# Two graph layers in one kernel: the first attention's output projection one slot later, its sums turned behind the products with the values

**Profile.** How to read it: one execution, slowest core, us unless ns; L and a number is a source line. 1 busy time by engine, 2 the same in 40 slices (tenths; PEclk the granted TensorE clock), 3 DMA queues, 4 the chain that set the end, 5 groups by cost and what they waited for, 6 DMA issues and landing times.

```text
span 3126.7 us, 75383 instructions
## 1 busy us (share of the span) xinstructions
PE 3013.9 (96%) x27909; PEld 2052.0 (66%) x27909; DVE 2484.9 (79%) x6763; ACT 2006.7 (64%) x3709; POOL 1672.0 (53%) x1512
## 2 busy tenths in 40 slices
PE   6999999999999989999999999999999999999994
PEld 4666666666666646666666667777777777777773
DVE  6888888888888865666666668888888888888882
ACT  4666666666566665666666647777777777777773
POOL 2555555555555544444444445666666666666664
PEclk9999999999999999999999999999999999999997
DMA  5454444444444432322232234444444444444440
GB/s 176 128 143 147 140 137 135 142 130 141 133 140 133 144 94 78 72 78 78 75 75 78 72 117 135 137 137 144 142 139 142 143 141 141 137 137 137 141 126 30
DMA packets 360385, 382.56 MB, mean 122 GB/s; under 512 B 101312, under 2 KB 268864, under 8 KB 360000
## 3 DMA queue, kind: packets, MB, share of 16 engines
q1 hardware_dynamic: 358848, 376.04, 40.1%
q10 hardware_dynamic: 1152, 1.52, 0.2%
HBM read 242.16 MB, written 118.49 MB: 115 GB/s over the span
## 4 chain that ended last, share of the span: by engine, by line
PE 74%; POOL 8%; DVE 7%; issue 7%; ACT 3%; DMA 1%; SPq 0%; POOLq 0%; DVEq 0%; ACTq 0%
PE bank_down L2300 4%; PE bank_pairs L2179 4%; PE bank_score L1581 4%; PE bank_pairs L2182 3%; PE bank_down L2579 3%; PE bank_down L2580 3%; PE bank_down L2581 3%; PE bank_score L2204 3%; PE bank_pairs L2579 3%; PE bank_pairs L2193 3%; PE bank_pairs L2581 3%; PE bank_pairs L2580 3%; PE bank_proj L2164 3%; PE bank_proj L2166 3%; PE bank_proj L2165 3%
## 5 line engine op out<-in xcount | busy, mean ns | idle before, releaser
L2529 DVE TENSOR_TENSOR f_gl<-f_act,f_gh 128x512 f16<-128x512 f32 x256 | 280.4, 1096 | 238.5 <-ACT f_act L2449 238.3
L1896 ACT ACTIVATE f_gh<-bank_pairs 128x512 f32<-128x512 f32 x512 | 304.0, 594 | 243.1 <-PE bank_pairs L2182 243.0
L2108 DVE CUSTOM_DVE_ANT_0 b_junk<-bank_score,b_mask 128x256 bf16<-128x256 f32 x1024 | 390.2, 418 | 41.9 <-issue 41.3
L1414 DVE TENSOR_TENSOR a_linked<-a_prob,a_mask 128x1024 f32<-128x1024 f32 x256 | 358.3, 1400 | 0.6 <-ACT a_prob L1209 0.6
L2000 POOL TENSOR_TENSOR f_xb<-f_gh 128x512 f32<-128x512 f32 x256 | 335.5, 1310 | 36.1 <-ACT f_gh L1896 35.9
L2444 ACT ACTIVATE f_gh<-bank_pairs,s_f_b 128x512 f16<-128x512 f32 x256 | 175.4, 685 | 246.4 <-PE bank_pairs L2581 246.4
L1984 POOL TENSOR_TENSOR b_nw_root<-b_nw_var,b_minus_halves 128x2 f32<-128x2 f32 x128 | 112.4, 878 | 402.8 <-DVE b_nw_neg_mean L2049 402.8
L1209 ACT ACTIVATE a_prob<-bank_down 128x1024 f32<-128x1024 f32 x256 | 258.9, 1011 | 106.6 <-PE bank_down L1495 100.7
L1407 DVE TENSOR_REDUCE a_neg_max<-bank_pairs 128x4 f32<-128x1024 f32 x256 | 307.2, 1200 | 1.2 <-PE bank_pairs L1508 1.2
L1902 ACT ACTIVATE bank_pairs<-bank_pairs 128x512 f32<-128x512 f32 x512 | 305.7, 597 | 0.0
L2579 PE MATMUL bank_down<-s_w,f_gh 128*128 128x256 f16 x1024 | 279.1, 273 | 2.2 <-ACT a_prob L1209 1.4
(11 more groups left out here) (279 smaller groups left out, 9398.1 us busy)
## 6 DMA issues: line engine op xcount, KB each, us to landing
qk_scratch<-a_qk SPq DMA_DIRECT2D x128, 256.0 KB, 2.2
qk_scratch<-b_qk SPq DMA_DIRECT2D x128, 256.0 KB, 2.3
a_stack_a<-qk_scratch SPq DMA_DIRECT2D x192, 128.0 KB, 2.9
a_stack_b<-qk_scratch SPq DMA_DIRECT2D x192, 128.0 KB, 2.9
first_rows<-qk_scratch SPq DMA_DIRECT2D x192, 128.0 KB, 2.8
f_gl<-qk_scratch SPq DMA_DIRECT2D x192, 128.0 KB, 2.8
a_x_sb<-x_t SPq DMA_DIRECT2D x64, 256.0 KB, 2.8
a_adj_sb<-adj_t SPq DMA_DIRECT2D x64, 256.0 KB, 2.9
```

Source lines behind the costliest of these rows:

```text
L1414: nc.vector.tensor_tensor(linked[:, k], prob[:, k], mask[:, be[1] % 2].unsqueeze(1).to_broadcast([P, 2, NT * N]), ALU.mult).then_inc(link_ ...
L1896: nc.scalar.activation(prob[:, he], score_t[s].rearrange("p t n -> p (t n)"), ACT.Exp, scale=ALPHA).then_inc(exp_done, 1)
L2108: last = nc.vector.tensor_tensor_reduce(junk[:, s, it], score[s][:, it], mask[:, i, it], -1.0, 3e38, ALU.add, ALU.min, neg_max[:, i, col:c ...
L2529: nc.vector.tensor_tensor(gl[:, bu[1] % 2, f], act32[:, f % 2], gh[:, bu[1] % 2, f], ALU.subtract).then_inc(low_done, 1)
```

**Timings so far.**

- time, median of 3 runs: 3125.62 us (3124.68 to 3132.41)
- span of the profiled execution: 3126.7 us
- PE busy: 3013.9 us, 96%
- DVE busy: 2484.9 us, 79%
- ACT busy: 2006.7 us, 64%
- POOL busy: 1672.0 us, 53%
- 400 to 600 us: PE, DVE, ACT, POOL busy: 196.41, 173.68, 123.02, 106.91 of 200 us

**Task.**

```python
q = (src @ Wq + bq).reshape(Bb, Nn, h, dh).transpose(0, 2, 1, 3)
k = (src @ Wk + bk).reshape(Bb, Nn, h, dh).transpose(0, 2, 1, 3)
scores = jnp.einsum('bhid,bhjd->bhij', q, k) / np.sqrt(dh)
attn = jax.nn.softmax(scores, axis=-1)
out = jnp.zeros_like(q)
for r in range(Wv.shape[0]):
    v_r = (src @ Wv[r] + bv[r]).reshape(Bb, Nn, h, dh).transpose(0, 2, 1, 3)
    mask = (adj_matrix == r)[:, None]
    out = out + jnp.einsum('bhij,bhjd->bhid', attn * mask, v_r)
attn_out = out.transpose(0, 2, 1, 3).reshape(Bb, Nn, Dm) @ Wo + bo
x = _ln(src + attn_out, g1, beta1)
ff = jax.nn.gelu(x @ W1 + b1, approximate=False) @ W2 + b2
return _ln(x + ff, g2, beta2)
...
# the second layer: an attention of its own, a projection and a normalization
```

**Modification.** The first attention's out, y, stats, z, affine and store go from slots 48, 49, 50, 52, 53 and 54 to one slot later each. In TensorE's slot function the block that turns the sums moves from ahead of the output projection to behind the products with the values; its slot, 42, stays. TensorE's order in the eight slots of a batch was S, out, values, turn_max | ST, k | S, turn_sum, values | ST, v0 | S, values, spread | ST, v1 | S, values | ST, q, and is now S, values, turn_max | ST, out, k | S, values, turn_sum | and so on as before. On VectorE, y goes from behind the masking of one slot to the head of the next, ahead of the low half of k, and stats from ahead of the low half of k to behind the next slot's masking.

```diff
--- before.py
+++ after.py
@@ -944,8 +944,8 @@
     AT = {"load": 0, "xh": 4, "xl": 5, "q": 7, "k": 9, "v0": 11, "v1": 13, "q_hi": 8, "k_hi": 10, "q_lo": 8, "k_lo": 10,
           "v0_out": 12, "v1_out": 14, "adj": 10, "store_qk": 11, "edges": 15, "S": 16, "max": 17, "mask": 22,
           "turn_max": 24, "m_hi": 25, "m_lo": 25, "store_m": 26, "ST": 29, "exp": 30, "masked": 31, "values": 34, "res": 36,
-          "evac": 41, "turn_sum": 42, "rinv": 43, "spread": 44, "resb": 45, "norm": 46, "hh": 46, "hl": 47, "out": 48, "y": 49,
-          "stats": 50, "z": 52, "affine": 53, "store": 54}
+          "evac": 41, "turn_sum": 42, "rinv": 43, "spread": 44, "resb": 45, "norm": 46, "hh": 46, "hl": 47, "out": 49, "y": 50,
+          "stats": 51, "z": 53, "affine": 54, "store": 55}
     STEPS_TAIL = AT["store"] // H
     FPARTS = 8
     FCOLS = 2 * DC * FF // FPARTS
@@ -1512,13 +1512,6 @@
                         pe.wait_ge(y_ready, B)
                         pe.wait_ge(odd_found, 1)
                         nc.tensor.matmul(back_bank[:], ones[:], odd[:], start=True, stop=True).then_inc(odd_counted, 1)
-                    if bv := due(t, h, "turn_sum"):
-                        pe.wait_ge(sums_out, count(bv, 1, 1))
-                        if (n := after(back(bv, 1), 1, 1)) is not None:
-                            pe.wait_ge(y_ready, n)
-                        for it in range(NT):
-                            last = nc.tensor.transpose(back_bank[:, it * P:(it + 1) * P], sums_sb[:, it * P:(it + 1) * P], ident[:])
-                        last.then_inc(sums_turned, 1)
                     if bf := due(t, h, "out"):
                         pe.wait_ge(hl_ready, count(bf, 1, 1))
                         for tt in range(NT):
@@ -1591,6 +1584,13 @@
                         if (n := after(back(bm, 1), 1, 1)) is not None:
                             pe.wait_ge(max_out, n)
                         nc.tensor.transpose(sums_t[:, N:N + P], neg_max[:, bm[1] % 2], ident[:]).then_inc(max_turned, 1)
+                    if bv := due(t, h, "turn_sum"):
+                        pe.wait_ge(sums_out, count(bv, 1, 1))
+                        if (n := after(back(bv, 1), 1, 1)) is not None:
+                            pe.wait_ge(y_ready, n)
+                        for it in range(NT):
+                            last = nc.tensor.transpose(back_bank[:, it * P:(it + 1) * P], sums_sb[:, it * P:(it + 1) * P], ident[:])
+                        last.then_inc(sums_turned, 1)
                     if bv := due(t, h, "spread"):
                         pe.wait_ge(rinv_wide_ready, count(bv, 1, 1))
                         for c in range(DC):
```

**Estimate beforehand.** TensorE was taken to set the first attention's pace at 17.39 us a batch. The new ring would add 0.8 us (51 us) or, with average maskings, 0.4 (26 us); 0.65 was taken, 42 us in all: 3167 us, range 3120 to 3186.

**Outcome.** New time over old: 1.0088, so slower.

The changed kernel takes 3155.9 us (median of 4 runs, 3148.5 to 3158.31) against 3126.22 us (4 runs) before: a ratio of 1.0088, 95% interval 1.0073 to 1.0103, or 29.7 us more. The profiled execution has a span of 3152.0 us, 25.3 more than that of before.

The account below looks back on a forecast made before the run.

Parts of the forecast that it names:

- The projection's wait for GpSimd's low half of the normalized heads goes: First attention, TensorE: issued one slot later, the output projection finds the low half ready; the wait was 15.1 us in 46 batches.
- It is worth 0.33 us a batch, 21 us: First attention: removing the output projection's wait takes 0.33 us from each batch, 21 us over 64 batches.
- The ring closes, and TensorE waits for the last masking: Last masking, second-half products, turned sums, reciprocal, two maxima and two maskings form a loop, with the statistics ahead of the last masking.
- The ring takes 18.2 us, 0.8 more than a batch: That loop, with 0.1 us for the handover, outlasts a batch by 0.8 us, 51 us in all; 0.4, 26 us, with average maskings.
- forecast 10.94: TensorE's part of the loop: 11.07 us less the removed wait, 10.74, with the turned sums out about 0.2 later.
- forecast 7.15: VectorE's part of the loop, reciprocal to end of last masking: 5.74 us plus 1.41 for the statistics.
- cut to 0.65 a batch: Added time taken for each batch of the first attention, 42 us in all, between the 0.8 and 0.4 us estimates.
- TensorE sets the pace before, at 17.39 us a batch: First attention before the change: TensorE was taken as the limit, with a batch of 800/46 = 17.39 us.
- GpSimd's chain would start later and add to the loss: GpSimd's work behind the statistics, up to the projection's low half, also starts later; no separate size given.
- The way to the other side: the ring never closes: VectorE catches up in its gaps and the 21 us are gained: 3104.6 us; chance of faster by over 0.3%: 0.16.

**Why the prediction was right in direction and in its ring, and what it had wrong.**

The main cause is shown: the change puts VectorE's statistics between the reciprocal and the last masking and at the same time lets the reciprocal start only after the later turned sums. Together with the products that need the masking this makes a ring (last masking, products, turned sums, reciprocal, maxima, maskings and statistics, and back to the last masking) of 17.92 us, where a batch took 17.54. With the statistics alone put back to their old slot, and all else as changed, a batch took 17.08 us and the kernel 3097.46 us: 31.2 us faster than before instead of 29.7 slower. The statistics' place is thus worth 0.84 us a batch in the changed kernel. With the turned sums alone put back ahead of the products a batch took 17.33 and the kernel 3123.81 us. It takes both to make the kernel slower by this ring.

- *The projection's wait for GpSimd's low half of the normalized heads goes.* It did: TensorE listed 15.1 us of it between 200 and 1000 us before, and none after; the low half is done at 620.69 and the projection starts at 620.77, 0.43 us behind the scores ahead of it, as where nothing is waited for.
- *It is worth 0.33 us a batch, 21 us.* Too small. With the statistics alone put back to their old slot, the wait was gone with nothing in its place, and a batch fell from 17.54 to 17.08, by 0.46. The list of waits counts TensorE's idle time from the modelled end of the matmul before. Matmuls of this shape are on record with 0.27 us each but follow each other every 0.11, so 0.16 us of every such stall hides under the last one's tail: 0.33 + 0.16 = 0.49, near to the 0.46. The Trainium skill, Perfetto Trace Analysis, "Identifying the Most-Contended Engine", states that matmul busy time is not a good measure of how close a kernel is to the roofline (the limit of the chip), since pipelined TensorE instructions look smaller in the trace. The trace agrees in so far that busy time misjudged what was left: busy for 784.89 of 800 us TensorE seemed to have 1.9% to give, and gave 2.6%.
- *The ring closes, and TensorE waits for the last masking.* It did, 45 times in 800 us, 0.76 us each by the list.
- *The ring takes 18.2 us, 0.8 more than a batch.* It took 17.92, 0.38 more. TensorE's part was 10.79 us from the products to the end of the turned sums, against a forecast 10.94: from the products to the scores behind the turned sums it took 10.63 us, 0.44 less than before, where 0.33 was taken off for the removed wait. VectorE's part took 7.04. The forecast 7.15 came of a batch of 17.39 us; with the measured 17.54 the same sum gives 7.30, from which the last masking took 0.17 (1.62 us instead of 1.79) and the statistics 0.10 (1.31 instead of 1.41). These three terms, 0.15, 0.17 and 0.10, are the 0.42 us that the forecast had too much. By judgement it was cut to 0.65 a batch, which took back 0.15 of them and made the forecast 42 us, where 29.7 were measured.
- *TensorE sets the pace before, at 17.39 us a batch.* This step failed. A batch took 17.54 us, and what set it was a ring from the reciprocal over ScalarE and five GpSimd instructions to the projection and back; TensorE alone needs 17.08, as the kernel with the statistics put back shows. The turned sums alone moved behind the products, all slots as before, lengthened that ring to 17.76 and the kernel to 3145.38 us, where about 3126 had been expected. The 17.39 came from 46 waits counted in 800 us, and a count has an error of one. It did not touch the added time: the forecast puts the last masking one batch later by the same figure that it then takes off the ring.
- *GpSimd's chain would start later and add to the loss.* It started later, and no wait of TensorE came of it, but that was close: 0.08 us lay between the end of the low half and the projection, and where the projection waited for it, before, the handover alone took 0.06. The way from the reciprocal over the statistics and GpSimd to the projection and back, added up from the trace of the changed kernel, is 3.86 + 8.91 + 0.06 + 5.07 = 17.90 us, beside the 17.92 of the ring through the masking. So a shorter masking alone would by this sum have gained next to nothing; the statistics put back open both rings. No run separates the two.
- *The way to the other side: the ring never closes.* It stayed open only where the statistics stood in their old slot.

The masking's length goes with what GpSimd does. A masking of the same size takes 1.21 us where GpSimd is idle meanwhile (at 609.17 after the change); the last one took 1.80 before, when it began 0.71 us ahead of the end of GpSimd's addition to the residual (617.60 against 618.31), and 1.62 after, when it began 0.54 ahead of the end of the low half of x (613.34 against 613.88). The GpSimd instruction behind it was then stretched too: the addition to the residual, begun at 613.84 during the masking, took 2.27 us after the change, against 1.26 before. The Trainium skill, SBUF — State Buffer, "Who interferes with whom", states that a VectorE instruction with two inputs in SBUF contends with a GpSimd instruction that reads SBUF, by an exclusive lock. The trace agrees within 0.15 us: 1.21 + 0.54 = 1.75 for a measured 1.62, and 1.21 + 0.71 = 1.92 for 1.80.

**What to carry to other kernels.**

In a software pipeline over several engines, moving one stage by one slot moves its other engines' work too: list, for each engine, what the moved instructions now stand in front of, and follow that to the next thing another engine waits for. Where a wait returns once a batch, go round the ring that holds it and add its durations and handovers; the longest ring is the period, and the removal of a wait brings only the distance to the next one, which by its sum was here only 0.02 us shorter. Read the period from two successive starts of one instruction, not from a count in a window.

**What the runs showed that was not expected.**

- A wait listed for TensorE understates the stall: 0.33 us listed, 0.46 us a batch gained when it was gone; 0.76 us listed for the masking, 17.92 - 17.08 = 0.84 gained with the statistics back in their old slot.
- An instruction of GpSimd on 16 rows of 128 elements, the low half of the maxima, took 0.42 us before and 1.48 us after, when it began with a masking of VectorE (603.30 beside 603.29). It was off the path both times.
